# Three stages of a twelve-stage decoder kernel written out: ternary projection, gated MLP, mixture of experts

## The chip, the cores and the metric

The kernel runs on one core of a Trainium2 chip. The metric is device time in microseconds (us), the median of repeated runs. TensorE (PE) has two clock levels, 1.2 and 2.4 GHz; a granted clock of 0.50 in the profile is the lower, 1.00 the upper.

## The reference

Four decoder layers, each with attention, cross-attention and a feed-forward part, twelve stages in all, numbered 0 to 11 in the code and here. The state x is 2048 tokens by 256 (32 sequences of 64), float32, and each stage ends in a residual sum and a layer norm. The change speaks of three stages (it counts from 1, so its 6, 9 and 12 are stages 5, 8 and 11 here):

```
# stage 5, ternary projection
thr = 0.7 * mean(|w|, axis=-1);  q = +1 / 0 / -1 by w > thr, w < -thr
y = x @ (w + (q - w)).T + bias                       # 256 -> 256
# stage 8, gated MLP
gate, up = split(x @ w_gate_up.T)                    # 256 -> 2 x 1024
y = (silu(gate) * up) @ w_down.T
# stage 11, mixture of 8 experts, one per token, 256 slots each
probs = softmax(xt @ Wg);  eidx = argmax(probs);  gate = probs[eidx]
pos = place of the token in its expert;  keep = pos < 256
y = gate * keep * expert_eidx(xt) + silu(xt @ sw1) * (xt @ sw3) @ sw2
x = layernorm(x + y)                                 # in every stage
```

## The kernel before

x stays in SBUF as 16 tiles of 128 tokens (NT = 16). Each engine runs its own program, stage after stage, and all synchronisation is by semaphores that count upward. Every engine begins a stage only when all 16 tiles of the stage before are written (`L.after("x_written", 0)`), so the stages follow each other without overlap. SP loads the weights of the next stage at the start of each stage. The work of an engine is in the order of its program; nothing reorders it. All matmuls are float32; the trace has two records for one such matmul, and one for a transpose.

**Stage 4** (cross-attention, `l4_*`) is written out tile by tile with the helpers `core_*`. On VectorE (DVE) an iteration t does the residual of tile t-1, the softmax maximum and shift of t+2, the normalisation of t, then statistics and `core_write` of t-1. On PE `core_pv(t)` waits for `r_kept` of tile t-1. The change puts work behind the `core_write` of iteration 6 (L1319 to L1321) and behind PE's and ScalarE's iteration 11.

**Stage 5** (`l5_*`, L1333 to L1391) first makes the ternary weight on DVE (nine kinds of instruction on two halves), PE turns it (L1339) and ScalarE (ACT) copies it. Then a hardware loop handles two tiles per pass: ACT copies x (L202), PE transposes (L248), ACT copies out of PSUM (L255), PE multiplies (L373) and adds the bias by a matmul with one row (L375), and DVE does residual and norm with GpSimd (POOL) for the power -0.5.

**Stage 8** (`l8_*`, L3157 to L3208) is a hardware loop over four groups of four tiles. A group is copied by ACT (L3086), transposed by PE (L3094) and copied again (L3101). Then come eight steps of 128 hidden channels: `gate_up(c)` (L3169: 4 matmuls of 512 columns), ACT's Tanh (L3193), two DVE instructions that make silu times up (L3201, L3204), and `down(c-1)` (L3176: 4 matmuls of 256 columns). After the eighth step DVE does residual (L3108), statistics, and the write of x (L3125); the next group's copy waits for this.

**Stage 11** (`l11_*`, L1916 to L2154) has a loop over four groups: transpose, router logits (L1969), three chunks of gate and up for the shared expert (L1956, 12 matmuls of 512 columns), down (L1982), and the sum with x on DVE. Then DVE computes the routing (L2079 to L2109, with two PE matmuls L1987, L1988 between), POOL scatters the 16 tiles to slots in HBM (L2137), and a loop runs the eight experts in pairs: rows and weights by SP's DMAs, transposes (L1998), gate and up (L1956, 12 matmuls of 256 columns), down (L2011), a DVE copy (L2117), and a store by POOL (L2143). At the end of each pair DVE waits for both stores. POOL then gathers 16 tiles (L2148), and DVE and POOL finish tile by tile in pairs (L2126, L226 to L239). SP stores x in one DMA (L3982).

Of the kernel before, what the change touches and what calls it, by code (L numbers as in the profile page):

```python
# [21 lines left out]
TOK = B * S  # L22
# [25 lines left out]
OWN_DMA = ("gathered0", "gathered1", "gathered2", "gathered3", "scattered", "fetched", "slot_y_out0", "slot_y_out1", "ctx_loaded0", "ctx_loaded1")  # L48
# [122 lines left out]
def l5_places(m, ar):  # L171
    attn_places(m, ar)
    m.ta, m.tb, m.tern, m.ternT, m.tstat = (ar.take([m.chains, D]), ar.take([m.chains, D]), ar.take([m.chains, D]), ar.take([m.chains, D]),
                                            ar.take([m.chains, 4]))
# [1070 lines left out]
def l4_names():  # L1245
    n = core_names()
    n.update({"fill_ready": 8 * GROUPS, "fill_kept": 8 * GROUPS, "v_swapped0": 32 * GROUPS // 2, "v_swapped1": 32 * GROUPS // 2,
              })
    return n
# [9 lines left out]
def l4_pe(pe, m, L):  # L1259
# [6 lines left out]
    for t in range(-2, NT):  # L1266
# [19 lines left out]
        if t >= 0:  # L1286
            core_out(pe, m, L, t, m.w["l4_wo"])


def l4_act(act, m, L):  # L1290
    act.wait_ge(*L.after("ones_set", 1))
    for t in range(-2, NT):
        fills = quad_fills(t)
        if t == -2:
            for n in fills[0:8]:
                l4_take(act, m, L, n)
            fills = fills[8:]
        if 0 <= t + 1 < NT:
            core_pT_copy(act, m, L, t + 1)
        if t >= 0:  # L1300
            core_oT_copy(act, m, L, t)
        for n in fills:
            l4_take(act, m, L, n)
        if t + 2 < NT:
            core_exp(act, m, L, t + 2)


def l4_dve(dve, m, L):
    for t in range(-2, NT + 1):
# [16 lines left out]
def l5_names():  # L1326
    n = per_tile(*TILE, "xT_ready", "xT_kept", "y_ready")
    n.update({"abs_ready": 2, "abs_sum": 2, "thr_ready": 2, "nthr_ready": 2, "above_ready": 2, "below_ready": 2,
              "tern_ready": 2, "off_ready": 2, "ternw_ready": 2, "ternT_ready": 1, "ternT_kept": 1})
    return n  # L1330


def l5_pe(pe, m, L):  # L1333

    pe.wait_ge(*L.after("ternw_ready", 2))
    pe.wait_ge(*L.after("x_written", 0))
    for k in range(2):
        for h in range(2):
            ins = pe.transpose(m.bank(0, 0)[:, (k * 2 + h) * P:(k * 2 + h + 1) * P], m.tern[:, h, k * P:(k + 1) * P], m.ident[:])  # L1339
    ins.then_inc(L.s("ternT_ready"), 1)  # L1340
    pe.wait_ge(*L.after("ternT_kept", 1))
    with pe.Fori(0, NT // m.chains) as r:
        i = m.chains * r
        pe_xT(pe, m, L, i)
        for j in range(m.chains):
            pe.wait_ge(*L.after("xT_kept", i + j + 1))
            pe_proj(pe, m, m.proj(j)[:, 0:D], m.ternT, j, m.w["l5_b"][0:1, :]).then_inc(L.s("y_ready"), 1)


def l5_act(act, m, L):  # L1350
    act.wait_ge(*L.after("ternT_ready", 1))
    act.copy(m.ternT[:, :, :], m.bank(0, 0)[:, :].rearrange("p (k o) -> p k o", k=2)).then_inc(L.s("ternT_kept"), 1)
    with act.Fori(0, NT // m.chains) as r:
        i = m.chains * r
        act_copy_x(act, m, L, i)
        act_xT(act, m, L, i)


def l5_dve(dve, m, L):
    w = m.w["l5_w"]  # L1360
    dve.wait_ge(m.s_w[5], 16 * m.n_w[5])
    for h in range(2):
        dve.scalar_tensor_tensor(m.ta[:, h, :], w[:, h, :], -1.0, w[:, h, :], ALU.mult, ALU.max).then_inc(L.s("abs_ready"), 1)
    for h in range(2):
        dve.wait_ge(*L.after("abs_ready", h + 1))
        dve.tensor_reduce(m.tstat[:, h, 0:1], m.ta[:, h, :], AX.X, ALU.add).then_inc(L.s("abs_sum"), 1)
    for h in range(2):

        dve.wait_ge(*L.after("abs_sum", h + 1))
        dve.tensor_scalar(m.tstat[:, h, 1:2], m.tstat[:, h, 0:1], 1.0 / D, 0.7, ALU.mult, ALU.mult).then_inc(L.s("thr_ready"), 1)  # L1370
    for h in range(2):
        dve.wait_ge(*L.after("thr_ready", h + 1))
        dve.tensor_scalar(m.tstat[:, h, 2:3], m.tstat[:, h, 1:2], -1.0, None, ALU.mult).then_inc(L.s("nthr_ready"), 1)
        dve.tensor_scalar(m.ta[:, h, :], w[:, h, :], m.tstat[:, h, 1:2], None, ALU.is_gt).then_inc(L.s("above_ready"), 1)
    for h in range(2):
        dve.wait_ge(*L.after("nthr_ready", h + 1))
        dve.tensor_scalar(m.tb[:, h, :], w[:, h, :], m.tstat[:, h, 2:3], None, ALU.is_lt).then_inc(L.s("below_ready"), 1)
    for h in range(2):
        dve.wait_ge(*L.after("below_ready", h + 1))
        dve.wait_ge(*L.after("above_ready", h + 1))  # L1380
        dve.tensor_tensor(m.ta[:, h, :], m.ta[:, h, :], m.tb[:, h, :], ALU.subtract).then_inc(L.s("tern_ready"), 1)
    for h in range(2):

        dve.wait_ge(*L.after("tern_ready", h + 1))
        dve.tensor_tensor(m.ta[:, h, :], m.ta[:, h, :], w[:, h, :], ALU.subtract).then_inc(L.s("off_ready"), 1)
    for h in range(2):
        dve.wait_ge(*L.after("off_ready", h + 1))
        dve.tensor_tensor(m.tern[:, h, :], m.ta[:, h, :], w[:, h, :], ALU.add).then_inc(L.s("ternw_ready"), 1)
    with dve.Fori(0, NT // m.chains) as r:
        i = m.chains * r  # L1390
        dve_residual_norm(dve, m, L, i, "y_ready", lambda j: m.proj(j)[:, 0:D])  # L1391
# [497 lines left out]
def l11_names():  # L1889
    n = {k: NT for k in ("x_written", "r_kept", "stats_ready", "aggr_ready", "var_ready", "rstd_ready")}  # L1890
    n.update({k: GROUPS for k in ("xs_copied", "xsT_ready", "xsT_kept", "logits_ready", "logits_kept", "shared_ready",
                                  "shared_kept")})
    n.update({k: GROUPS * NC + E11 * NC for k in ("gu_ready", "tanh_ready", "silu_ready", "h_kept")})
# [3 lines left out]
    n.update({"zeros_ready": 1, "slots_zeroed": 16, "scattered": 16 * NT, "fetched": 16 * NT, "route_step": 17,  # L1897
# [4 lines left out]
def l11_places(m, ar):  # L1902
    group_places(m, ar)
    m.r, m.bn, m.stat = ar.take([2, D]), ar.take([2, 6]), ar.take([2, 16])
    m.th, m.sg, m.hT = ar.take([2, 512]), ar.take([2, 512]), ar.take([NC, 512])
# [6 lines left out]
    m.xd, m.xdT, m.ys = ar.take([2, 2, D]), ar.take([2, 2 * P]), ar.take([2, 2, D])  # L1912
# [3 lines left out]
def l11_sync(sp, m, L):  # L1916
    sp.wait_ge(*L.after("zeros_ready", 1))
# [3 lines left out]
    ring = m.w["l11_ring"]  # L1921
    slots = xd[0:TOK, :].rearrange("(e h p) d -> e p h d", h=2, p=P)
    w1, w3, w2a, w2b = (m.dram["moe8_" + n] for n in ("w1", "w3", "w2a", "w2b"))

    def expert(ap, e):
        return ap[bass.ds(e, 1)].rearrange("a p n -> (a p) n")

    def weights(j, e):
        done = L.s("expert_w%d" % j)
        sp.dma_start(ring[:, j, 0:704], expert(w1, e)).then_inc(done, 16)  # L1930
# [2253 lines left out]
```

## Time and profile before

| | us |
|---|---|
| median of 3 runs (lowest, highest) | 3086.62 (3083.37, 3091.7) |
| the profiled execution | 3094.38 |
| its span, first to last instruction | 3092.3 |
| PE busy | 2610.2 (84%) |
| DVE busy | 1824.7 (59%) |
| ACT busy, POOL busy | 1171.9, 837.5 |
| granted TensorE clock, mean | 0.901 |

How to read the rows below. A row of a window has start:end and length in us; then the busy us and the count of instructions of PE, PEld (PE's weight loads), DVE, ACT and POOL; then the granted clock, the busy share of the DMA engines, and GB/s. A row of a timeline has the start and the duration in us, engine, source line, operation, output and inputs with shapes, and the count of instructions merged in the row; in brackets stands how long the engine was idle before it, and what released it. The stages' bounds are read from the last write of x of one stage.

### The profile page before, as it was taken

What the parts mean: (1) busy time and instruction counts of PE and PEld (TensorE: products, weight loads), DVE (VectorE), ACT (ScalarE), POOL (GpSimd) and SP (SyncE); (2) the same over time, 40 slices, a digit from 0 to 9 for tenths busy, and PEclk for the clock granted to TensorE, in tenths of its full rate; (3) what the DMA queues carried; (4) which work ended last, traced back from release to release, by engine and by line L of the source; (5) the groups of instructions that cost most, each with busy time, mean ns of one, the idle gap of its engine ahead of it and who ended that gap; (6) DMA issues with size and microseconds to landing.
All of it is one profiled execution on the core that took longest, in us unless ns stands there. A gap on an engine that the chain in (4) does not pass through costs nothing.

```text
span 3092.3 us, 58221 instructions
## 1 busy us (share of the span) xinstructions
PE 2610.2 (84%) x23322; PEld 1658.5 (54%) x23322; DVE 1824.7 (59%) x3225; ACT 1171.9 (38%) x1980; POOL 837.5 (27%) x913
## 2 busy tenths in 40 slices
PE   7868489888977999999999979999877889787581
PEld 4546267565644566666666654544444456565361
DVE  3765434683534899998999944555433246581223
ACT  4454200443512666666666630111211135561010
POOL 1343200210111565666665520000000012130203
PEclk9878679998957999999999989999989899797796
DMA  2010820000002333333333330000000010001031
GB/s 81 2 34 11 228 62 15 17 17 19 17 7 93 114 107 108 105 104 104 109 109 105 92 108 6 1 3 1 1 18 0 0 41 18 20 3 56 34 125 61
DMA packets 101486, 166.41 MB, mean 54 GB/s; under 512 B 23090, under 2 KB 54548, under 8 KB 99988
## 3 DMA queue, kind: packets, MB, share of 16 engines
q1 hardware_dynamic: 98292, 153.98, 16.9%
q0 software_dynamic: 2944, 8.92, 0.9%
q8 instruction: 179, 2.93, 0.4%
q14 instruction: 71, 0.58, 0.1%
HBM read 144.63 MB, written 11.53 MB: 51 GB/s over the span
## 4 chain that ended last, share of the span: by engine, by line
PE 63%; issue 11%; DVE 10%; ACT 4%; DMA 3%; POOL 3%; SPq 1%; DVEq 0%; POOLq 0%; ACTq 0%
PE banks L2387 7%; PE banks L2347 7%; PE banks L2342 7%; PE banks L2768 5%; PE banks L1713 4%; PE banks L1956 3%; PE banks L2782 3%; PE banks L2376 2%; PE banks L3504 2%; PE banks L2834 2%; PE banks L2362 2%; PE banks L3468 2%; PE banks L3488 2%; PE banks L3453 1%; PE banks L373 1%
## 5 line engine op out<-in xcount | busy, mean ns | idle before, releaser
L2481 DVE SCALAR_TENSOR_TENSOR work<-banks,weights,work 128x496 f32<-128x496 f32 (+2 forms) x408 | 297.8, 732 | 68.9 <-ACT work L2440 48.4
L2387 PE MATMUL banks<-work 128*128 128x256 f32 x1024 | 248.6, 386 | 1.0 <-DVE work L2570 1.0
L2347 PE MATMUL banks<-work,weights 128*128 128x512 f32 x512 | 242.6, 596 | 3.4 <-ACT work L2445 3.4
L2342 PE MATMUL banks<-work,weights 128*128 128x512 f32 x512 | 242.8, 597 | 0.1
L2624 POOL TENSOR_TENSOR work<-work 128x512 f32<-128x512 f32 x128 | 184.2, 1439 | 139.1 <-PE banks L2376 137.2
L2635 POOL TENSOR_TENSOR work<-work 128x512 f32<-128x512 f32 x124 | 170.7, 1377 | 116.1 <-ACT work L2460 116.0
L2387 PEld LDWEIGHTS banks<-work 128*128 128x128 f32 x1024 | 184.3, 190 | 26.0 <-issue 1.0
L2968 DVE TENSOR_TENSOR work<-banks,weights 128x1024 f32<-128x1024 f32 x96 | 116.7, 1222 | 124.0 <-PE banks L2768 124.0
L2347 PEld LDWEIGHTS banks<-work,weights 128*128 128x128 f32 x512 | 98.0, 192 | 127.3 <-issue 123.2
L2607 POOL TENSOR_TENSOR work<-work 128x512 f32<-128x512 f32 x128 | 144.6, 1130 | 55.4 <-DMA work<-decay_rows 55.2
L2440 ACT ACTIVATE work<-banks,weights 128x512 f32<-128x512 f32 x128 | 98.9, 772 | 134.2 <-PE banks L2342 134.1
L2529 DVE TENSOR_SCALAR work<-work 128x512 f32<-128x512 f32 x128 | 138.6, 1083 | 2.5 <-POOL work L2607 2.5
L2342 PEld LDWEIGHTS banks<-work,weights 128*128 128x128 f32 x512 | 97.2, 191 | 70.3 <-issue 64.0
L2570 DVE TENSOR_TENSOR work<-work 128x512 f32<-128x512 f32 x128 | 128.8, 1006 | 4.4
L3519 ACT COPY work<-banks 128x1024 f32<-128x1024 f32 x64 | 64.7, 1012 | 171.7 <-PE banks L3468 171.7
L3588 POOL TENSOR_SCALAR work<-work 128x1 f32<-128x1 f32 x96 | 21.4, 223 | 396.2 <-DVE work L3577 396.2
L3169 PE MATMUL banks<-work,weights 128*128 128x512 f32 x256 | 124.2, 633 | 4.7 <-ACT work L3101 4.7
L3539 DVE TENSOR_REDUCE work<-banks 128x16 f32<-128x1024 f32 x64 | 78.2, 1221 | 71.3 <-PE banks L3460 64.6
L3072 POOL TENSOR_TENSOR work<-work,mhalf 128x1 f32<-128x1 f32 x16 | 8.8, 552 | 403.8 <-DVE work L3006 403.8
L2561 DVE SCALAR_TENSOR_TENSOR work<-work,weights,banks 128x256 f32<-128x256 f32 x256 | 110.8, 473 | 9.9 <-PE banks L2376 1.4
L1713 PE MATMUL banks<-work 128*128 128x256 f32 x512 | 113.6, 386 | 3.0 <-DVE work L1823 3.0
L1956 PE MATMUL banks<-work,weights 128*128 128x256 f32 (+3 forms) x288 | 97.4, 498 | 15.7 <-DVE work L2052 9.7
(459 smaller groups left out, 5469.2 us busy)
## 6 DMA issues: line engine op xcount, KB each, us to landing
weights<-in_mamba_in SPq DMA_DIRECT2D x128, 258.5 KB, 3.2
work<-decay_rows SPq DMA_DIRECT2D x256, 128.0 KB, 2.9
weights<-in_mamba_out SPq DMA_DIRECT2D x128, 129.0 KB, 2.1
work<-in_moe_w1v SPq DMA_DIRECT2D x12, 768.0 KB, 13.6
weights<-in_moe_w SPq DMA_DIRECT2D x16, 352.0 KB, 3.7
work<-in_moe_w SPq DMA_DIRECT2D x12, 384.0 KB, 15.4
work<-work SPq DMA_DIRECT2D x16, 272.0 KB, 4.0
work<-work SPq DMA_DIRECT2D x32, 68.0 KB, 2.1
```

The costliest lines, as they stand in the source:

```text
L1713: ins = pe.matmul(m.flat(T % 8)[:, 0:D], m.big[:, T % 2, q * P:(q + 1) * P], m.yw[:, q, :], start=(q == 0), stop=(q == NS - 1))
L1956: ins = pe.matmul(m.flat(2 * side + c % 2)[0:rows, 0:width], w[:, k, at:at + rows], moving[:, k, :], start=(k == 0), stop=(k == 1))
L2342: ins = pe.matmul(X, ring[:, 0, k, :], m.xsT[:, k, g, :], start=(k == 0), stop=(k == 1))
L2347: ins = pe.matmul(G, ring[:, 1, k, :], m.xsT[:, k, g, :], start=(k == 0), stop=(k == 1))
L2387: ins = pe.matmul(m.flat(6 + t // 2)[:, (t % 2) * D:(t % 2 + 1) * D], of_tile(m.h4[:, n % 4, :], t), m.wos[:, n % 2, :], start=(c == 0 and ...
L2481: ins = dve.scalar_tensor_tensor(y3[:, :, shift:S], x3[:, :, 0:S - shift], tap[:, 3 - shift:4 - shift], y3[:, :, shift:S], ALU.mult, ALU.add)
L2529: dve.tensor_scalar(m.ed[:, n % 8, :], m.ed[:, n % 8, :], 0.0, None, ALU.min).then_inc(L.s("capped"), 1)
L2570: dve.tensor_tensor(m.h4[:, n % 4, :], m.h2, m.g2[:, n % 5, :], ALU.mult).then_inc(L.s("hid4_kept"), 1)
L2607: pool.tensor_tensor(m.ed[:, n % 8, :].rearrange("p (t e i) -> p t e i", t=4, e=2), m.rows[:, n % 4, :].rearrange("p (t e i) -> p t e i", ...
L2624: pool.tensor_tensor(m.sx[:, n % 3, :].rearrange("p (t e i) -> p t e i", t=4, e=2), m.ed[:, n % 8, :].rearrange("p (t e i) -> p t e i", t= ...
L2635: pool.tensor_tensor(acc, acc, m.sq[:, n % 2, :], ALU.add).then_inc(L.s("sq_summed"), 1)
L2768: ins = pe.matmul(m.flat(n % 2), m.weff[:, kk, 6 * (q % 4) + k, :], m.xsT[q // 4 % 2][:, kk, :], start=(kk == 0), stop=(kk == 1))
```

## The change

- **Stage 5**: the ternary weight is made in stage 4 (DVE at iteration 6, PE and ACT at iteration 11) and kept beside the stage's weights. The stage itself goes by groups of four tiles, written out, with x transposed in place (no ACT copy of x), two PSUM pairs for the transposes and two for the products, residual of four tiles in one DVE instruction, and the write of group g-1 behind the statistics of group g.
- **Stage 8**: the 32 steps are written out as one chain. `turn` of the next group stands between steps (after steps 1, 3, 5), silu is ACT's own function, one DVE product instead of two instructions, and residual, statistics and write of a group stand among the steps of the next.
- **Stage 11**: all transposes and logits first; the routing on DVE stands beside the first shared group; two shared groups come before the experts and two after; rows of expert e+1 are transposed in the middle of expert e; y is stored by SP with no wait by pairs; the gather signals by quads; the sums go tile by tile with the write one tile behind. Silu is ACT's own function here too.
- The result is stored in four DMAs, one for each quad of tiles.

The core of the diff (the bodies of stage 5's ternary work are the same instructions with the two halves merged where the operation allows):

```
 def l4_pe:    # behind core_out
+        if t == 11:
+            pe.wait_ge(*L.after("ternw_ready", 1))
+            pe.wait_ge(*L.after("fill_kept", 8 * GROUPS))
+            ... 4 transposes into m.flat(4), then_inc("ternT_ready")
 def l4_act:   # behind core_exp
+        if t == 11:
+            act.wait_ge(*L.after("ternT_ready", 1)); act.copy(m.next.w["l5_ternT"], ...)
 def l4_dve:   # behind core_write(t - 1)
+        if t == 6:
+            l5_ternary(dve, m.next, L)
 def l5_pe:
+    turn(0)
+    turn(1)
+    for g in range(GROUPS):
+        product(g)            # 4 x (2 matmuls + 1 of one row, 256 columns); waits xsT_kept, r_kept(g-2)
+        if g + 2 < GROUPS:
+            turn(g + 2)       # 8 transposes
 def l8_pe:
+    turn(0)
+    for n in range(GROUPS * FI):
+        gate_up(n)
+        if n >= 1:
+            down(n - 1)
+        if n in (1, 3, 5):
+            turn(n // 2 + 1)
+    down(GROUPS * FI - 1)
 def l8_act:
-            act.activation(m.th[:, c % 2, :], m.flat(c % 2), ACT.Tanh, scale=0.5)
+        act.activation(m.sg[:, n % 2, :], m.flat(n % 2), ACT.Silu)
 def l8_dve:
+    for n in range(GROUPS * FI):
+        dve.tensor_tensor(m.hT[:, n % 2, :], m.sg[:, n % 2, :], m.flat(2 + n % 2), ALU.mult)
+        if n >= FI:   # n % FI == 0: quad_residual, 1: quad_stats, 3: quad_write of the group before
 def l11_pe:
+    turn(0); turn(1)
+    for g in range(GROUPS):
+        logits(g)
+        if g + 2 < GROUPS:
+            turn(g + 2)
+    pe.wait_ge(*L.after("logits_kept", GROUPS))
+    for g in range(SHARED_FIRST):       # SHARED_FIRST = 2
+        shared(g)                       # places() behind chunk 1 of group 0
+    slot_rows(0)
+    for e in range(E11):
+        expert(e)                       # gate/up, slot_rows(e + 1), down
+    for g in range(SHARED_FIRST, GROUPS):
+        shared(g)                       # the first of them waits slot_y_kept(8)
 def l11_dve:
+    experts_of_tokens(); hidden(0, 0, 512); hidden(0, 1, 512)
+    slots_of_tokens(); hidden(0, 2, 512); shared_sum(0)
+    ... hidden x3 and shared_sum of group 1; the experts; hidden of groups 2, 3
+    for T in range(8): combine(T)
+    shared_sum(GROUPS - 1)
+    for T in range(8, NT): combine(T)
 def l11_sync:
+    for e in range(E11):
+        if e + 2 < E11:
+            wait slot_x_T(e); rows(e + 2); wait slot_y_ready(e); weights(e + 2)
+        wait slot_y_kept(e); sp.dma_start(y_out[e], m.ys[:, e % 2])
```

## Rows read from the trace of the kernel before

**Rows 1.** Windows, one row each for stages 5, 8 and 11.

```profile
872.65:945.45 72.80, 59.79 (x132) 32.45 (x132) 26.87 (x106) 12.11 (x33) 9.21 (x16) 0.50 0.03 7
2284.13:2503.10 218.97, 183.64 (x544) 105.68 (x544) 62.60 (x136) 27.58 (x44) 4.04 (x4) 0.91 0.02 6
2794.35:3092.30 297.95, 167.79 (x612) 119.17 (x612) 75.80 (x215) 30.55 (x61) 45.84 (x56) 0.75 0.22 71
```

**Rows 2.** Timeline of stage 8, two steps.

```profile
2304.32 3.60 PE L3169 MATMUL banks<-work,weights 128*128 128x512 f32 x8
...
2308.59 0.69 DVE L3201 SCALAR_TENSOR_TENSOR work<-work,banks 128x512 f32<-128x512 f32 x1 [3.75 <-ACT work L3193]
...
2309.49 3.60 PE L3169 MATMUL banks<-work,weights 128*128 128x512 f32 x8
```

**Rows 3.** Timeline of stage 8, the boundary between two groups.

```profile
2332.72 1.42 DVE L3108 TENSOR_TENSOR work<-banks,work 128x256 f32<-128x256 f32 x4 [2.09 <-PE banks L3176]
...
2337.32 1.38 DVE L3125 TENSOR_SCALAR x<-work 128x256 f32 x4 [1.25 <-POOL work L3132]
...
2343.06 3.78 PE L3169 MATMUL banks<-work,weights 128*128 128x512 f32 x4 [1.16 <-ACT work L3101]
```

**Rows 4.** Windows of stage 8, after that boundary.

```profile
2343.00:2348.00 5.00, 4.94 (x6) 2.19 (x7) 0.00 (x0) 0.01 (x1) 0.00 (x0) 0.52 0.00 0
```

**Rows 5.** Timeline of stage 10, eight transposes at the high clock.

```profile
2707.53 1.09 PE L3256 MATMUL banks<-ident,work 128*128 128x128 f32 x8
```

**Rows 6.** Timeline of stage 5: ternary work, then products.

```profile
872.67 0.76 DVE L1363 SCALAR_TENSOR_TENSOR work<-weights 128x256 f32<-128x256 f32 x2
...
880.83 2.07 PE L373 MATMUL banks<-work 128*128 128x256 f32 x4
...
882.83 1.22 PE L375 MATMUL banks<-weights,ones_row 1*128 1x256 f32 x2
...
938.82 2.08 PE L373 MATMUL banks<-work 128*128 128x256 f32 x4
```

**Rows 7.** Timeline of stage 4, the tile at which the ternary work is put.

```profile
805.90 0.41 DVE L3582 TENSOR_SCALAR x<-work 128x256 f32<-128x256 f32 x1 [1.00 <-POOL work L3590]
...
807.43 1.07 PE L3488 MATMUL banks<-work 64*64 64x17 f32 x64
```

**Rows 8.** Windows of stage 4.

```profile
760.00:772.00 12.00, 12.00 (x119) 7.54 (x118) 3.11 (x7) 3.41 (x5) 0.79 (x2) 0.57 0.20 48
```

**Rows 9.** Timeline of stage 11, the first shared group.

```profile
2798.74 3.58 PE L1969 MATMUL banks<-weights,work 128*128 128x8 f32 x16 [1.16 <-ACT work L3101]
...
2802.17 12.04 PE L1956 MATMUL banks<-work,weights 128*128 128x512 f32 x24
```

**Rows 10.** Timeline of stage 11, routing and scatter.

```profile
2906.27 0.79 PE L1987 MATMUL banks<-work,weights 128*128 128x128 f32 x2 [5.42 <-DVE work L2093]
...
2910.34 1.11 POOL L2137 DMA_INDIRECT slot_x<-x,work  x1 [116.04 <-DVE work L2109]
...
2929.50 0.96 POOL L2137 DMA_INDIRECT slot_x<-x,work  x1 [0.30 <-issue]
...
2934.61 1.11 PE L1998 MATMUL banks<-ident,work 128*128 128x128 f32 x4 [27.12 <-DMA work<-slot_x]
```

**Rows 11.** Timeline of stage 11, two experts.

```profile
2948.29 5.44 PE L1956 MATMUL banks<-work,weights 128*128 128x256 f32 x24 [0.75 <-ACT work L2036]
...
2953.57 2.75 PE L2011 MATMUL banks<-weights,work 128*128 128x256 f32 x12
...
2971.93 5.44 PE L1956 MATMUL banks<-work,weights 128*128 128x256 f32 x24 [0.75 <-ACT work L2036]
```

**Rows 12.** Windows of stage 11, the sums over all tiles.

```profile
3052.70:3084.35 31.65, 0.00 (x0) 0.00 (x0) 22.41 (x88) 0.00 (x0) 9.15 (x16) 0.50 0.00 0
```

**Rows 13.** DMA issues of stage 11: KB each, median us from issue to landing.

```profile
out_x<-x SPq DMA_DIRECT2D x1, 2048.0 KB, 7.5
```

**Rows 14.** Groups of ScalarE, whole span: count, busy us, mean ns, idle before.

```profile
L2445 ACT ACT_TABLE_LOAD x32 | 41.1, 1283 | 0.6
```

More of the change, by code:

```diff
@@ new lines, in l5_pe, with product @@
+    w = m.w
+    def product(g):
+        at = 4 + 2 * (g % 2)
+        pe.wait_ge(*L.after("xsT_kept", g + 1))
+        if g >= 2:
+            pe.wait_ge(*L.after("r_kept", g - 1))
+        for q in range(4):
+            out = m.flat(at + q // 2)[:, (q % 2) * D:(q % 2 + 1) * D]
+            for k in range(2):
+                pe.matmul(out, m.xsT[:, g, k, q * P:(q + 1) * P], w["l5_ternT"][:, k, :], start=(k == 0), stop=False)
+            ins = pe.matmul(out, m.ones_row[0:1, :], w["l5_b"][0:1, :], start=False, stop=True)
+        ins.then_inc(L.s("y_ready"), 1)
@@ L1963, in l11_pe, with turn, logits @@
     pe.wait_ge(m.s_w[11], 16 * m.n_w[11])
-    with pe.Fori(0, GROUPS) as g:
-        pe_group_T(pe, m, L, g, [m.flat(6), m.flat(7)])
+    def turn(g):
+        if g >= 2:
+            pe.wait_ge(*L.after("xsT_kept", g - 1))
+        for h in range(2):
+            for q in range(4):
+                ins = pe.transpose(m.flat(4 + 2 * (g % 2) + h)[:, q * P:(q + 1) * P], m.x[:, 4 * g + q, h * P:(h + 1) * P], m.ident[:])
+        ins.then_inc(L.s("xsT_ready"), 1)
+    def logits(g):
         pe.wait_ge(*L.after("xsT_kept", g + 1))
@@ L2024, in l11_act @@
         for c in range(NC):
             rows = CHUNKS[c][1]
-            act.wait_ge(*L.after("gu_ready", NC * g + c + 1))
-            act.activation(m.th[0:rows, c % 2, :], m.flat(c % 2)[0:rows, :], ACT.Tanh, scale=0.5).then_inc(L.s("tanh_ready"), 1)
-        act.wait_ge(*L.after("shared_kept", g + 1))
+            pe.wait_ge(*L.after("h_kept", n0 + c + 1))
+            for h in range(2):
+                ins = pe.matmul(m.flat(4 + e % 2)[:, h * D:(h + 1) * D], m.hT[0:rows, c, h * P:(h + 1) * P],
+                                ring[0:rows, 1408 + c * D:1408 + (c + 1) * D], start=(c == 0 and h == 0),
+                                stop=(c == NC - 1), skip_group_check=True)
@@ L2056, in l11_dve, with take_rows @@
+    def take_rows(e):
+        act.wait_ge(*L.after("slot_x_T", e + 1))
+        act.copy(m.xdT[:, e % 2].rearrange("p k t -> p (k t)"), m.flat(6 + e % 2)).then_inc(L.s("slot_xT_kept"), 1)
+    take_rows(0)
+    for e in range(E11):
+        hidden(l11_block("expert", e), 2 * P)
+        if e + 1 < E11:
+            take_rows(e + 1)
+    for g in range(SHARED_FIRST, GROUPS):
+        hidden(l11_block("shared", g), 512)
 def l11_dve(dve, m, L):
@@ new lines, in l11_dve @@
+    hidden(0, 2, 512)
+    shared_sum(0)
+    for g in range(1, SHARED_FIRST):
+        for c in range(NC):
+            hidden(l11_block("shared", g), c, 512)
+        shared_sum(g)
+    for e in range(E11):
+        for c in range(NC):
+            hidden(l11_block("expert", e), c, 2 * P)
+        dve.wait_ge(*L.after("slot_y_ready", e + 1))
+        if e >= 2:
+            dve.wait_ge(*L.after("slot_y_out%d" % (e % 2), 16 * (e // 2)))
+        dve.tensor_copy(m.ys[:, e % 2].rearrange("p h d -> p (h d)"), m.flat(4 + e % 2)).then_inc(L.s("slot_y_kept"), 1)
@@ L2131, in l11_pool @@
+    for g in range(SHARED_FIRST, GROUPS):
+        for c in range(NC):
+            hidden(l11_block("shared", g), c, 512)
+        if g < GROUPS - 1:
+            shared_sum(g)
+    for T in range(8):
+        combine(T)
+    shared_sum(GROUPS - 1)
+    for T in range(8, NT):
+        combine(T)
+    core_write(dve, m, L, NT - 1)
 def l11_pool(pool, m, L):
```

576 lines of the change are left out of this document (314 added, 262 removed).

## The prediction

> **What bounds the kernel now.** First I cut the span into stages (windows by stage) and looked only at those that the change touches. Stages 5, 8 and 11 take 72.8, 219.0 and 298.0 us [rows 1]. They are serial: no engine enters a stage before x of the last one is complete, so what a stage saves comes off the end, us for us. In each the reader should compare busy time with length. PE is busy 60 of 73, 184 of 219 and 168 of 298 us, DVE and ACT far less. So PE bounds stages 5 and 8, and in stage 11 PE has 130 us of holes. The last number of interest is the granted clock: 0.50 in stage 5 throughout, 0.91 in 8, 0.75 in 11.
>
> Then the timeline inside each stage. In stage 8 one step lasts 5.17 us (start to start), PE has no hole in it, and DVE idles 3.75 us of it before each pair of its 0.69 us instructions [rows 2]. Between two groups PE stands from about 2332.7, when residual begins, to 2343.06: residual, statistics, power, write, copy, transposes, copy, 10.4 us, of which the transposes are PE's only work [rows 3]. Then it runs at the low clock for 5 us (0.52 in that window [rows 4]; four records take 3.78 us against 3.60 for eight). Eight steps (41.4) + 10.4 + about 3.0 = 54.8, four times 219: the sum closes. In stage 11 the holes are one wait of 27.1 us for routing and scatter [rows 10], about 3.6 us per expert, and the end, where PE has nothing from 3028 on.
>
> **Stage 8.** New length, by PE: first turn and copy 2.3; 32 steps x 5.17 = 165.4 [rows 2]; one cold start, 2.5, and the last product not covered, 0.5 [rows 4]; three further turns in the chain, at 1.09 each [rows 5], 3.2; then residual to write, as now from 2332.72 to 2338.70, 6.0 [rows 3]. Sum 180, gain 39. The new Silu costs what Tanh did if ACT is not late; ACT and DVE need under 2.1 us of a step of 5.17, the copy and the residual about 1 us more in some steps, so they stay hidden, and dropping one DVE instruction is worth nothing. The statistics (2.2) and the write (1.4) fit in DVE's 3.75 of idle time plus 0.7. If that cover were gone, a step would be late by at most 1 us, eight times: 8 us, one end. The other end is no cold start, 2.5 better.
>
> **ACT's function table.** The trace has table loads of 1.283 us each [rows 14], none in stages 7 end to 11 now, since one table serves Exp and Tanh there. With Silu there are three more: in stage 8 (hidden behind the second gate and up), in stage 9's first Exp (nothing covers it: +1.3), and in stage 11 (DVE's second product waits for PE longer than that). So +1.3, with ends 0 and 3.9. The Trainium skill ("ScalarE: Activation LUTs", section on what ACT_TABLE_LOAD costs) speaks against this edit: it has the same 1283 ns and adds a drain of 1380 ns, about 2.66 us for each switch. By the page the exposed part would be 2.7 us instead. The trace shows no such second part between a load and the activation after it in stage 6, so the page would move the forecast by 1.4 us at most.
>
> **Stages 4 and 5.** The ternary work leaves stage 5: DVE starts it at 872.67 and the first product starts at 880.83 [rows 6]. Products then go at one tile in 3.15 us (2.00 for two full matmuls, 1.15 for the one-row matmul), a pair in (938.82 - 880.83 - 3.15) / 7 = 7.83 us [rows 6], all at the low clock. New: a group is 4 x 3.15 + eight transposes, 1.97 at the low clock (twice the 1.09 of [rows 5]) = 14.6, four groups 58.4, then the end of a group of four as in stage 8, 6.2, and 0.3 to start: 64.9. Gain 7.9. Here is the choice on which most hangs: does the clock rise? PE will be without holes, against holes of about 0.9 us in 7.83 now. But now too it multiplies 6.3 us on end with the same mix of full and one-row matmuls, eight times, and the granted clock is 0.50 in all of it; in stage 8 it rose after 5 us of full matmuls [rows 4]. So I take low. At the high clock 58.4 becomes about 36 (8 us cold, the rest halved): 22 us better.
>
> In stage 4 DVE gets about 5.0 us of ternary work behind the write of tile 5 (805.90 [rows 7]). Queued behind it is the residual of tile 6, and PE's product of tile 7, at 807.43 [rows 7], waits for that residual, which now ends at 806.6. So 0.8 of the 5.0 is slack and PE stands 4.2 us. After such a stop the low clock is likely, and this stage can work 12 us without a hole at 0.57 [rows 8], so another 0 to 6; I take 4. The turn and copy of the ternary weight add 0.8. Stage 4: +9, with ends 5 and 11. Together the two stages lose 1.1.
>
> **Stage 11**, from its start T. Four turns at 1.97 and four logits at 3.58 [rows 9], all cold: T+22.6. First shared group: chunk 0 cold 5.0, chunk 1 3.4 (12.04 for the three [rows 9], 3.43 each when warm), the two place matmuls 0.7: T+31.7. They wait for the first part of the routing, which PE sees as at most 5.4 us [rows 10] from T+22.7: covered. Chunk 2, 3.4, and down, 5.3 (twice the 2.75 of [rows 11]), then the second shared group 15.5: T+55.9. Meanwhile DVE does the products of chunks 0 and 1 (T+32.6) and the second part of the routing, 3.3: T+35.9; POOL starts 0.9 later; first to last scatter 19.2, last scatter to the first transpose of rows 5.1 [rows 10]: T+61.1. PE stands 5.2 us, then 1.9 for transposes and copy, and 2.6 for a cold expert. Of the 27.1 us wait, 5.2 is left.
>
> Experts: gate and up 5.2 (5.44 less pipelining), down 2.6 [rows 11], four transposes 0.5 in the middle: 8.3 each, against (2971.93 - 2948.29) / 2 = 11.8 now [rows 11]. Eight end at T+131. Wait for the last copy 0.9, two shared groups 31: T+163. Behind them lie the last store and the gather (16 x 1.26 + 6, ends at about T+158): hidden, with 5 us to spare. DVE starts the sums 4 us before PE ends. They have 22.4 us of DVE work in 31.7 [rows 12]; with the write one tile behind I take 25.6, between these two, + the fourth shared sum 1.4 + the last power 1.5: T+187. The store of 2 MB lands in 7.5 now [rows 13]; only a quarter is left at the end, 1.9 to 7.5, I take 4: T+191. Gain 298 - 191 = 107.
>
> **Sum.** 39 + 107 - 1 - 1.3 = 144 from the 3094.4 of the profiled execution (3092.3 of span, 2.1 around it) gives 2951. That execution is 7.8 above the median of 3086.6, so the median should be 2943.
>
> **The rivals.**
> - Stage 5 warms up: for it, PE loses its last holes; against it, the eight stretches above. 2943 - 22 = 2921.
> - The experts stay at their pace, because weights, rows and the y store now share SP's queue. Four weight transfers (1056 KB), rows and y must pass in 8.3 us instead of 11.8. Against it: now they land while DVE waits for the store of a pair. The eight would cost 8 x 3.5 = 28: 2971. The same size comes out if the routing is not covered (20 to 22 us of the wait come back).
> - Slower: the clock in stage 8. The chain now has transposes in it, and if PE were granted the low clock a step would be 10.3 us; all 32 would cost 165 more, the stage 345 instead of 219, the kernel 3108. It decides from 28 of the 32 steps on (144 / 5.17). Nothing but the 5 us after a stop [rows 4] shows the low clock there.
> - The change does not do what it says: the sums or shared groups do not hide the gather, or written-out code stalls the engines. Worth 10 to 20 us: about 2960.
>
> **How the numbers follow.** My case 0.60, 2930 to 2958 by the ends above; warm stage 5 0.18; experts or routing as slow as now 0.13; the small failures 0.07; slower 0.02. The range 2914 to 2974 takes in the first three with their spread. 0.3% is 9 us, about what can be told from no change, so the time is faster by more with 0.97, the same with 0.01, slower with 0.02.
>
> **What would show it.** Stage 8 about 180 us at a clock near 0.98, with no hole above 1 us on PE after the first group; stage 5 about 65 at 0.50; stage 4 about 9 longer; in stage 11 a wait for rows of about 5 us, experts at 8.3, sums at 1.6 a tile. The prediction is wrong if stage 5 shows 1.00, if gate and up waits for weights, or if stage 4 takes the stop without losing clock.

## The result, and the profile after

| | before | after |
|---|---|---|
| median us (lowest, highest), four runs each | 3089.15 (3083.37, 3091.7) | 2907.83 (2902.51, 2916.96) |
| profiled execution, its span | 3094.38, 3092.3 | 2906.39, 2904.5 |
| granted clock, mean | 0.901 | 0.931 |

The ratio of the times is 0.9419, 95% interval 0.939 to 0.9447. The forecast was 2943 with a range from 2914 to 2974: the sign was right, the kernel is 35 us faster than forecast, and the time lies 6 us below the range. The median of before in this table has one run more than the 3086.62 from which the forecast was made.

By windows, stages 4, 5, 6 to 7, 8, 9 to 10 and 11 of the kernel after (columns as in [rows 1], which has three of them before; bounds are the last writes of x):

```profile
719.00:874.99 155.99, 130.46 (x1877) 86.71 (x1876) 75.06 (x144) 69.01 (x105) 15.36 (x35) 0.90 0.07 18
874.99:912.97 37.98, 31.87 (x128) 20.35 (x128) 17.94 (x56) 4.05 (x4) 4.75 (x4) 0.90 0.05 14
912.97:2251.43 1338.46, 1266.45 (x9428) 759.09 (x9428) 993.21 (x1406) 619.20 (x964) 517.03 (x424) 0.97 0.25 73
2251.43:2429.23 177.80, 170.76 (x544) 101.15 (x544) 39.71 (x88) 24.44 (x37) 4.05 (x4) 0.99 0.02 8
2429.23:2720.78 291.55, 246.94 (x4326) 168.63 (x4326) 190.29 (x326) 164.40 (x293) 80.49 (x129) 0.90 0.08 22
2720.78:2904.50 183.72, 150.97 (x612) 111.76 (x612) 57.55 (x155) 27.36 (x54) 47.84 (x64) 0.87 0.36 116
```

The first window begins 3.1 us before stage 4's true start (722.11). Set against the forecast's own terms:

| gain, us | predicted | measured | difference |
|---|---|---|---|
| stages 0 to 3, untouched | 0 | -2.7 | -2.7 |
| stage 4 (153.2 to 152.9) | -9 | 0.3 | 9.3 |
| stage 5 (72.8 to 38.0) | 7.9 | 34.8 | 26.9 |
| stages 6, 7 | 0 | 0.2 | 0.2 |
| stage 8 (219.0 to 177.8) | 39 | 41.2 | 2.2 |
| stages 9, 10 | -1.3 | -0.3 | 1.0 |
| stage 11 (298.0 to 183.7) | 107 | 114.3 | 7.3 |
| sum | 143.6 | 187.8 | 44.2 |

The miss at the median is 35 and not 44, because the forecast took 7.8 off for the profiled execution of before, while that of after lies 1.4 below its own median.

**Stage 5** holds most of the miss. PE's timeline (columns as in [rows 6]) at its start, and its third turn:

```profile
875.04 3.44 PE L3948 MATMUL banks<-ident,x 128*128 128x128 f32 x16 [2.61 <-DVE x L3648]
878.32 1.03 PE L1351 MATMUL banks<-weights,work 128*128 128x256 f32 x4
879.28 0.69 PE L1352 MATMUL banks<-weights,ones_row 1*128 1x256 f32 x2
...
892.53 1.09 PE L3948 MATMUL banks<-ident,x 128*128 128x128 f32 x8
```

Two turns stand on end: sixteen transposes in 3.44 us, at or near the low clock (eight take 1.09 us at the high one [rows 5]). The first product behind them is already at the high clock: 1.03 us for two full matmuls where [rows 6] have 2.07, and 0.69 for the one-row matmul where they have 1.22. It stays so to the last product. The same kernel in a later execution:

```profile
876.13 3.67 PE L3948 MATMUL banks<-ident,x 128*128 128x128 f32 x16 [2.61 <-DVE x L3648]
879.60 1.91 PE L1351 MATMUL banks<-weights,work 128*128 128x256 f32 x4
881.44 0.73 PE L1352 MATMUL banks<-weights,ones_row 1*128 1x256 f32 x2
```

Here the first product is still almost wholly at the low clock and the one-row matmul behind it is not: the clock is up some 5 us after the start, and the stage takes 39.1 instead of 38.0.

**Stage 8**, one step in its middle and the write of the group before, which lies beside it:

```profile
2313.15 3.60 PE L3223 MATMUL banks<-work,weights 128*128 128x512 f32 x8
...
2317.42 0.69 DVE L3262 TENSOR_TENSOR work<-work,banks 128x512 f32<-128x512 f32 x1 [4.47 <-ACT work L3254]
2318.02 1.38 DVE L3983 TENSOR_SCALAR x<-work 128x256 f32<-128x256 f32 x4
...
2318.31 3.60 PE L3223 MATMUL banks<-work,weights 128*128 128x512 f32 x8
```

Start to start it is 5.16 us, as in [rows 2]. The write that PE waited for in [rows 3] now stands while PE works, and DVE was idle 4.47 us before its product.

**Stage 4**, where DVE's ternary work was put (PE's timeline at the stop):

```profile
810.46 1.90 PE L3554 MATMUL banks<-work 64*64 64x17 f32 x64 [4.19 <-DVE work L3631]
```

PE stands 4.19 us (4.2 was forecast) and comes back at the low clock: the product that took 1.07 in [rows 7] takes 1.90. Two tiles that took 14.6 us take 22.0. Yet the stage as a whole is no longer than before. In this execution it has the high clock in stretches where the other had the low one:

```profile
760.00:772.00 12.00, 10.85 (x214) 8.51 (x207) 6.78 (x12) 6.88 (x11) 0.79 (x2) 1.00 0.20 48
856.00:872.00 16.00, 10.96 (x250) 8.28 (x242) 8.08 (x20) 3.90 (x6) 2.37 (x6) 0.98 0.01 2
```

The first is the stretch of [rows 8], 0.57 before. The second was at 0.51 before.

**Stage 11**, PE at the start; POOL's first and last scatter; PE's wait for the first rows, its first two experts:

```profile
2720.82 3.67 PE L1959 MATMUL banks<-ident,x 128*128 128x128 f32 x16 [6.16 <-POOL x L3756]
2724.29 2.06 PE L1966 MATMUL banks<-weights,work 128*128 128x8 f32 x16
2726.21 1.07 PE L1959 MATMUL banks<-ident,x 128*128 128x128 f32 x8
...
2729.44 1.95 PE L1959 MATMUL banks<-ident,x 128*128 128x128 f32 x8
...
2751.69 1.11 POOL L2195 DMA_INDIRECT slot_x<-x,work  x1 [30.93 <-DVE work L2142]
...
2770.82 0.96 POOL L2195 DMA_INDIRECT slot_x<-x,work  x1 [0.31 <-issue]
...
2775.84 1.08 PE L2003 MATMUL banks<-ident,work 128*128 128x128 f32 x4 [4.15 <-DMA work<-slot_x]
2777.59 7.98 PE L1945 MATMUL banks<-work,weights 128*128 128x256 f32 x24 [0.68 <-ACT work L2074]
...
2788.44 5.35 PE L1945 MATMUL banks<-work,weights 128*128 128x256 f32 x24
```

From the first scatter to the last it is 19.1 us (19.2 in [rows 10]). The wait is 4.15 (27.12 in [rows 10], 5.2 forecast), the experts come each 8.2 us (8.3 forecast), and the first one is cold, 7.98 against 5.35. At the end of the stage, DVE's sums go one tile in 1.57 us, and x leaves in four transfers (KB each, median us):

```profile
2878.14 0.48 DVE L2149 SCALAR_TENSOR_TENSOR work<-work 128x256 f32<-128x256 f32 x1
...
2879.71 0.48 DVE L2149 SCALAR_TENSOR_TENSOR work<-work 128x256 f32<-128x256 f32 x1
```

```profile
out_x<-x SPq DMA_DIRECT2D x4, 512.0 KB, 2.9
```

**ACT's function table**, at the switch back in stage 9:

```profile
2448.31 1.57 ACT L1478 ACTIVATE work<-banks,sb_c_hmask_q 128x256 f32<-128x256 f32 x4
2449.90 1.28 ACT L3578 ACT_TABLE_LOAD   x1
2451.19 1.06 ACT L3578 ACTIVATE work<-work 128x1024 f32<-128x1024 f32 x1
```

The load starts 0.02 us after the work ahead of it ends, and the activation 0.01 us after the load. Stages 9 and 10 together are 0.3 us longer; stage 9, which has this load, is 1.2 us shorter (153.6 against 154.8).

### The profile page after: what moved, and what is told of

It reads as the page before. It is cut to its first block, busy times and chain, and to the rows that moved or that the text cites. A ratio compares the mean times of both kernels' runs of the same rounds, so it can differ in the third digit from the quotient of the medians.

```text
span 2904.5 us, 57252 instructions
## 1 busy us (share of the span) xinstructions
PE 2552.1 (88%) x23322; PEld 1635.9 (56%) x23322; DVE 1778.1 (61%) x3078; ACT 1158.8 (40%) x1939; POOL 834.3 (29%) x909
## 4 chain that ended last, share of the span: by engine, by line
PE 71%; DVE 10%; issue 4%; ACT 3%; DMA 2%; POOL 2%; SPq 1%; DVEq 0%; POOLq 0%; ACTq 0%
PE banks L2438 8%; PE banks L2398 7%; PE banks L2393 7%; PE banks L2819 5%; PE banks L1701 4%; PE banks L3223 4%; PE banks L2833 3%; PE banks L1945 3%; PE banks L2427 2%; PE banks L2885 2%; PE banks L3570 2%; PE banks L2413 2%; PE banks L3233 2%; PE banks L3534 2%; PE banks L3554 2%
## 5 line engine op out<-in xcount | busy, mean ns | idle before, releaser
L2398 PE MATMUL banks<-work,weights 128*128 128x512 f32 x512 | 242.2, 596 | 3.3 <-ACT work L2496 3.3
L2393 PE MATMUL banks<-work,weights 128*128 128x512 f32 x512 | 242.6, 596 | 0.1
L3223 PE MATMUL banks<-work,weights 128*128 128x512 f32 x256 | 116.7, 600 | 1.2 <-ACT work L3954 1.2
L2496 ACT ACTIVATE work<-banks 128x512 f32<-128x512 f32 x128 | 76.4, 597 | 86.5 <-PE banks L2398 86.2
```

Source lines behind the costliest of these rows:

```text
L2393: ins = pe.matmul(X, ring[:, 0, k, :], m.xsT[:, k, g, :], start=(k == 0), stop=(k == 1))
L2398: ins = pe.matmul(G, ring[:, 1, k, :], m.xsT[:, k, g, :], start=(k == 0), stop=(k == 1))
L3223: ins = pe.matmul(m.flat(2 * side + n % 2), w["l8_gu"][:, k, side * 1024 + c * P:side * 1024 + (c + 1) * P], m.xsT[:, g, k, :], start=(k = ...
```

## The experiments

Stage lengths below are from the last write of x of one stage to that of the next, in the profiled execution. Time is the median where there are several runs; the first four kernels and the two with spare transposes ran once each.

**Which feature of stage 5 kept its clock low before?** My forecast reasoned that products with one-row matmuls do not raise the clock; the rival cause is PE's stops of about 0.9 us in each pair of tiles. The first experiment takes the one-row matmuls, the bias, out of the kernel before.

```
-pe_proj(pe, m, m.proj(j)[:, 0:D], m.ternT, j, m.w["l5_b"][0:1, :]).then_inc(L.s("y_ready"), 1)
+pe_proj(pe, m, m.proj(j)[:, 0:D], m.ternT, j).then_inc(L.s("y_ready"), 1)
```

> The kernel before, with the bias of stage 5 left out (its one-row matmul is gone, the rest of the pair loop stays, so the output lacks the bias). If the mix of full and one-row matmuls kept the clock low, only full matmuls remain in the products and the granted clock of stage 5 rises: the stage shortens from 72.8 to below 50 us. If the stops of PE between the pairs kept it low, it stays at 0.50 and the stage only loses its sixteen one-row matmuls of 1.15 us: about 54 us.

Time 3066.1 against 3082.84 of before. Stage 5 takes 42.6 us. Windows of it:

```profile
886.00:890.00 4.00, 3.43 (x9) 2.84 (x10) 2.33 (x10) 1.41 (x4) 1.16 (x2) 0.50 0.00 0
890.00:894.00 4.00, 2.95 (x14) 1.93 (x12) 2.37 (x11) 1.10 (x4) 1.15 (x2) 0.98 0.00 0
```

The clock is up from about 890, behind two pairs between which PE stopped for 0.71 us (0.52 before), and then holds with stops of 0.8 to 1.1 us and PE busy only 2.95 of 4 us. So these stops alone did not hold it down; with the one-row matmuls gone it rose.

**What raised it in the kernel after?** There PE does turn, turn, product. The next kernel has turn, product, turn, product, so that no two turns stand together and one stop of 1.1 us for ACT's copy stands between each turn and its product. Both features change at once here.

```
     turn(0)
-    turn(1)
     for g in range(GROUPS):
         product(g)
-        if g + 2 < GROUPS:
-            turn(g + 2)
+        if g + 1 < GROUPS:
+            turn(g + 1)
```

> The kernel after, with only the order of PE changed in stage 5: turn, product, turn, product, so that PE stops for the copy (about 1.1 us) between each turn and its product, and the stage starts with 2 us of transposes and a stop instead of 3.4 us without one. If PE's products raise the clock by themselves once nothing stops them, it rises inside the first product (12.6 us at the low clock) and the stage takes 42 to 50 us. If the two turns in a row raised it and the mixed products only held it, it stays at 0.50 and the stage takes about 69 us (4 x 15.7 and the end of 6).

```profile
878.85 2.08 PE L1351 MATMUL banks<-weights,work 128*128 128x256 f32 x4 [1.16 <-ACT work L3953]
...
891.47 1.97 PE L3947 MATMUL banks<-ident,x 128*128 128x128 f32 x8
```

Stage 5 takes 69.0 us at 0.50 throughout; time 2939.56. PE works without a stop from 878.85 through four products and a turn to 893.4, and the clock does not rise. So what I read from [rows 6], that four such products in a row (12.6 us) do not raise it, was right, and it was not what decided.

To see whether the transposes do it, this kernel got sixteen spare transposes of x ahead of its first turn; and the kernel before got the same sixteen between the copy of its ternary weight and its loop over pairs.

```
+    for n in range(16):
+        pe.transpose(m.flat(6)[:, 0:P], m.x[:, 0, 0:P], m.ident[:])
     turn(0)
```

> The changed kernel with stage 5's PE order turn, product, turn, product (69.0 us at 0.50 when it ran), and 16 spare transposes of x without a stop ahead of the first turn. Theory (two turns on end raise the clock and the products hold it, full or with one-row matmuls): the clock is 1.00 before or in the first product and holds at least until the first wait for a copy; stage 5 takes 42 to 58 us. Rival (the order of the products matters, not the transposes ahead of them): the clock stays at 0.50 and stage 5 takes about 72 us, the 69 of that order and 3.5 for the spare work.

Stage 5 takes 65.4 us (72.6 had it stayed low); time 2939.16. PE:

```profile
878.11 3.67 PE L1361 MATMUL banks<-ident,x 128*128 128x128 f32 x16 [2.60 <-DVE x L3649]
881.58 1.92 PE L3949 MATMUL banks<-ident,x 128*128 128x128 f32 x8
884.65 1.13 PE L1351 MATMUL banks<-weights,work 128*128 128x256 f32 x4 [1.16 <-ACT work L3955]
...
893.59 1.84 PE L1351 MATMUL banks<-weights,work 128*128 128x256 f32 x4 [1.10 <-ACT work L3955]
```

The first product is at the high clock (1.13), where the same order without the spare work had 2.08. The turn behind the spare transposes was still at the low one (1.92), so nothing but transposes and one stop stood ahead of the rise. After the second stop of 1.1 us the clock falls and never returns. The length misses the 42 to 58 expected: the rise was right, that it would hold was not.

> The kernel before, with 16 spare transposes without a stop in stage 5 between the copy of the ternary weight and the loop over pairs (+1.8 to 3.5 us by itself). Theory (the transposes without a stop raise the clock, and in the old loop the stops of about 0.9 us and the one-row matmuls let it fall again): the clock is 1.00 in the first pair at least; stage 5 takes between 50 and 70 us against 72.8, depending on how long it holds. If the clock holds through the stage, it is about 52 and the grouping of four had no part in the gain of stage 5 but its first two turns. Rival (the old loop is cold whatever stands ahead of it): 0.50 throughout, about 76 us.

```profile
875.11 3.68 PE L1343 MATMUL banks<-ident,x 128*128 128x128 f32 x16 [0.73 <-ACT work L1354]
...
879.68 1.72 PE L373 MATMUL banks<-work 128*128 128x256 f32 x4
...
881.95 1.13 PE L373 MATMUL banks<-work 128*128 128x256 f32 x4
...
894.54 0.69 PE L248 MATMUL banks<-ident,work 128*128 128x128 f32 x2 [0.77 <-ACT work L202]
```

The old loop too gets the high clock, in its first product (1.72, still mostly low, then 1.13), keeps it for three pairs through two stops of 0.77 us, and loses it at the third, at 894. Stage 5 takes 67.6 us, spare work included, against 72.8; time 3087.42, within the runs of before.

**What keeps it high?** Next, the kernel after with PE made to wait for DVE's residual after each product (a stop of 1.3 to 1.4 us), and the kernel after with the old pair loop in stage 5 (the ternary work stays in stage 4).

```
         product(g)
+        pe.wait_ge(*L.after("r_kept", g + 1))
```

> The kernel after, with PE made to wait for the residual of each group before it goes on in stage 5: a stop of about 1.4 us behind each product, while the two turns in a row at the start stay. If stops of that size let the clock fall, stage 5 shows 0.50 for a good part and takes over 50 us. If the clock, once high, stands them, the stage takes 38.0 plus three stops of 1.4, about 42 us, at a clock of 0.90.

```profile
889.60 1.97 PE L3949 MATMUL banks<-ident,x 128*128 128x128 f32 x8 [1.39 <-DVE work L3962]
891.36 1.74 PE L1351 MATMUL banks<-weights,work 128*128 128x256 f32 x4
893.04 0.69 PE L1352 MATMUL banks<-weights,ones_row 1*128 1x256 f32 x2
...
910.47 2.07 PE L1351 MATMUL banks<-weights,work 128*128 128x256 f32 x4 [1.32 <-DVE work L3962]
```

Stage 5 takes 52.2 us, time 2927.61. The clock falls at each stop. Behind the first two stops stands one turn of eight transposes and, without a stop, its product: the clock is back within the first two matmuls of it (1.74 instead of 2.08, and 1.61 the second time), some 3 us after the stop. Behind the third stop stands no turn, and it does not come back in 12.6 us. So one turn is enough here, where the product follows it at once and the clock had been high until the stop.

> The kernel after, with stage 5's old pair loop on PE, ACT, DVE and POOL, and the ternary work left where the change put it, in stage 4. Both theories of the clock have the loop at 0.50: stage 5 takes 72.8 less the 7.0 of its ternary start, 65 to 66 us. If it shows the high clock instead, it was the ternary start on DVE, with PE stopped, that kept the stage low, and neither the stops nor the mix.

Stage 5 takes 64.5 us at 0.53, time 2939.65. It is not low throughout:

```profile
928.00:932.00 4.00, 3.24 (x13) 1.50 (x11) 1.87 (x5) 0.89 (x3) 0.00 (x0) 0.93 0.00 0
```

For 3.4 us around 930 the clock is high, with no transposes in a row ahead of it, and then low again. With the old loop put back and the ternary work still in stage 4, 26.5 of the 34.8 us are gone.

**What does the ternary work cost in stage 4?** Its nine kinds of instruction go one to an iteration, 2 to 10, instead of all behind iteration 6. The kernel after ran again beside it, and a third kernel has the spread work and, in stage 11, four spare matmuls of 512 columns in PE's wait for the first rows.

```
-        if t == 6:
-            l5_ternary(dve, m.next, L)
+        if 2 <= t <= 10:
+            l5_ternary(dve, m.next, L, t - 2)   # one of nine steps
```

> The changed kernel once more, as the measure for the three that follow. 2908 us, stage 5 at 38 us if two turns in a row always raise the clock; if that was a matter of the moment, one execution in some should show stage 5 between 45 and 65 us.

> The changed kernel with the nine steps of ternary work on DVE spread over iterations 2 to 10 of stage 4, one behind each write, instead of all behind the write of tile 5. No step is longer than the 0.8 us of slack, so PE's stop of 4.2 us and the slow tile behind it go: 7 us less than the changed kernel, about 2901. If the stop's cost was made good by the later clock of stage 4, the gain is 0 to 3 us.

> As the spread kernel, and in stage 11 four spare matmuls of 512 columns (3.4 us) on PE while it waits 4.15 us for the rows of the first expert. They compute nothing that is used. If the low clock of the first expert (7.98 us of gate and up against 5.35) comes of that wait, it is gone: 2.6 us less than the spread kernel. If the wait has no part in it, or the spare matmuls delay the rows, no change.

| | median us | ratio to before | stage 4 | stage 5 | stage 11 |
|---|---|---|---|---|---|
| after, again | 2915.27 | 0.9418 (0.9395 to 0.9441) | 155.0 | 39.1 | 184.1 |
| spread | 2907.15 | 0.9395 (0.9375 to 0.9416) | 145.6 | 38.0 | 188.6 |
| spread, spare matmuls | 2902.35 | 0.9392 (0.9374 to 0.9409) | 145.5 | 37.9 | 180.8 |

With the work spread, stage 4 took 145.6 and 145.5. With the burst it took between 152.9 and 158.5 in eight kernels, mean 155.1; without any of it (before, and three of these experiments) between 147.2 and 153.2, mean 151.0. So the burst costs about 4 us on the mean, spreading it costs nothing that can be seen, and one pair of traces (mine, 153.2 and 152.9) can tell neither, since the stage's stretches of low clock move by more. How much of the 145.6 and 145.5 is the spreading stays open: they lie below every kernel without any ternary work, and in the same two traces stage 3, whose code is the same everywhere, takes 182 us against 184 to 190 in all others. With the spare matmuls the first expert runs warm:

```profile
2762.45 0.66 PE L2003 MATMUL banks<-ident,work 128*128 128x128 f32 x4 [0.82 <-DMA work<-slot_x]
2763.78 5.45 PE L1945 MATMUL banks<-work,weights 128*128 128x256 f32 x24 [0.68 <-ACT work L2076]
```

It takes 5.45 against 7.98 (8.42 in the spread kernel without them), and the transposes before it 0.66 against 1.08. Of the 7.8 us between the two spread kernels in stage 11 only about 3.4 are this; the rest stands ahead of the spare matmuls, where the clock rose early in one and not in the other:

```profile
2718.20 3.42 PE L1966 MATMUL banks<-weights,work 128*128 128x8 f32 x16
```

This is the spread kernel's first group of logits, at the low clock throughout (2.06 in the kernel after; the one with spare matmuls had 1.91). Both kernels' medians are below those of the kernel after in the same series, the last by 0.4%; the intervals of the ratios still overlap, so a gain over it is likely and not shown. Both beat the kernel before.

**Is moving the ternary work what brings it?** The work goes back to the start of stage 5, the groups of four stay.

```
-        if t == 6:
-            l5_ternary(dve, m.next, L)       # in l4_dve; the turn and copy of t == 11 too
 def l5_dve(dve, m, L):
+    l5_ternary(dve, m, L)
```

> The changed kernel with the ternary work (nine DVE steps, four transposes, the copy) back at the start of stage 5, the groups of four kept. Theory (the whole gain of stages 4 and 5 is the clock, and moving the ternary work is worth nothing): stage 4 shortens by 7 to 9 us to about 146 as with the spread steps, stage 5 grows by the 7.9 us that the ternary work and its copy took before, to about 46, clock 1.00 soon after the two turns; total within 0.3% of the changed kernel, ratio to the kernel before 0.940 to 0.945. Rival (moving it is what brings the warm clock, since PE then comes into stage 5 without having stood): stage 5 is back at 0.50 and takes 38 + 8 + about 27 = 73 us, total about 25 us above the changed kernel, ratio about 0.950.

Ratio to before 0.9443 (0.942 to 0.9466), median 2915.12. Stage 5 takes 47.7 us:

```profile
877.43 1.26 PE L1338 MATMUL banks<-weights,work 128*128 128x256 f32 x4 [0.68 <-ACT weights L1365]
...
889.23 1.97 PE L3945 MATMUL banks<-ident,x 128*128 128x128 f32 x8
890.99 1.50 PE L1338 MATMUL banks<-weights,work 128*128 128x256 f32 x4
892.42 0.69 PE L1339 MATMUL banks<-weights,ones_row 1*128 1x256 f32 x2
```

The clock rose right behind the two turns, at 874.9, and the stops for the ternary weight (1.47 and 0.68 us) cost it again, but behind the third turn it came back at about 892 and stayed. So the warm stage 5 does not need the ternary work moved. Stage 4, expected at 146, took 153.1, no less than with the burst in the kernel after. In the ratios the move is worth 0.0025, some 8 us, with intervals that overlap.

**Native Silu.** Tanh and two DVE instructions back in stage 8.

> The changed kernel with Tanh and the two DVE instructions back in stage 8. My account has the instruction that Silu saves hidden behind PE: stage 8 stays at 178 us within 1, and the table load in stage 9 goes, worth 0 to 1.3 us. If DVE or ACT had become the bound with the residual among the steps, stage 8 grows by 5 us or more.

Ratio 0.9424 (0.9409 to 0.9438) against 0.9418, median 2915.32 against 2915.27; stage 8 takes 178.5 instead of 177.8. Dropping a DVE instruction there was indeed worth nothing that the time shows. The load in stage 9 is gone in this kernel, and the stage takes 154.6, not less than the 153.6 with it.

**The wait for routing.** In stage 11, one shared group ahead of the experts instead of two (`SHARED_FIRST = 1`).

> The changed kernel with one group of the shared expert ahead of the experts in stage 11 instead of two; the other three come behind them. Theory (the wait for routing and scatter is a chain of DVE, POOL and DMA of fixed length, and each group ahead of the experts hides its own 15.5 us of it): PE's wait for the first rows grows from 4.15 to about 19.7 us, PE ends 15.5 later, the rest is as it was, total +15.5 us, ratio to the changed kernel about 1.005. Rival (DVE's second part of the routing stands behind its products of the shared groups, so with fewer of them it is done sooner, or the third group at the end hides more of the sums and of the last store): under +8 us.

```profile
2777.16 1.12 PE L2003 MATMUL banks<-ident,work 128*128 128x128 f32 x4 [19.75 <-DMA work<-slot_x]
```

The wait is 19.75, as the sum gave; stage 11 takes 199.4, 15.7 more than in the kernel after; median 2924.26, ratio to before 0.9472 (0.9447 to 0.9497). The group that was moved had hidden its own length of the routing chain, us for us.

## Why the prediction was wrong in size and right in kind

**The step that failed: "So I take low".** It is the choice for stage 5's clock, and it carries 26.9 of the 44.2 us. The rival "stage 5 warms up" came true, with a chance of 0.18. Two readings led there. "Now too it multiplies 6.3 us on end with the same mix, eight times" was sound: the order turn, product, turn stays at 0.50 with 14.6 us on end. But what differed in the new order was not how long the products run. It was the turns ahead of them, sixteen transposes in 3.4 us, with a product behind them at once and no stop after that. I priced turns at 1.97 each and never asked what they do to the clock, although stage 8's rise in [rows 4] had told me that the kind of work matters. With sixteen transposes in a row ahead, spare ones or two turns, stage 5 reached the high clock in all ten traces that had them, 3 to 6 us after the first; without them it stayed low in the kernel before and in the order turn and product, and the old pair loop in the new kernel had it once, for 3.4 us, some 50 us into the stage. With the one-row matmuls left out it rose without any transposes in a row. The products with one-row matmuls did not raise it in 12.6 us on end, but held it for 28 us while PE did not stop; with stops of 0.8 to 1.4 us between them it was lost after three pairs, at the second stop or at the first. So neither cause that I weighed, one-row matmuls or stops, is the whole of it: with stops and no one-row matmuls the clock rose, with one-row matmuls and no stops it held, with both it was lost or did not come, but for the 3.4 us above.

The Trainium skill ("TensorE: Matmul & The Clock Gate", Part 4, PE-mode transpose) says that the high clock does not engage for transposes, with durations measured for bf16. The traces here disagree for float32: the first product after sixteen transposes took 1.03 us in the kernel after, and 1.13 where spare ones and a turn stood ahead of it, against 2.08 without them. The moment differs, though: in four other traces with the two turns the first product still took 1.91 or 1.92.

**Even that rival was too dear.** It gave stage 5 about 43 us; 38.0 is measured. Two things made the 5 us. The "about 36" does not follow from its own terms: 8 us cold and half of the other 50.4 are 33.2, which gives a stage of 40 and a gain of 25, not 22. And it allowed 8 us of cold work behind the start, where the clock was up after 3.4, worth 2.3 more. With stage 5 at 38.0 and all else as forecast the median would have been 2916, still inside the range; stages 4, 8 and 11, together 18.8 us better than forecast, took it out.

**Stage 4: +9, a term mis-sized.** The stop of 4.2 us was right (4.19), and the cold stretch behind it too (7.4 us more over two tiles, with the stop). What was wrong is to add it to the length of one execution: the stage lies between 147.2 and 153.2 us with no such work in it. The mean cost is about 4, and in this pair 0, which is luck of the two executions.

**Stage 11: 107 forecast, 114.3 measured.** Turns and logits ended at T+17.3, not T+22.6. 3.2 us of this are stage 5's reason: I took all of them as cold, and behind the first two turns the clock rose (third turn 1.07) before the 8-column logits lost it again (fourth 1.95). The other 2 are the sum's own: its terms were too dear, for wholly cold, as in five of the experiments' kernels, they ended at T+20.4. Slots, scatter, rows and experts follow with that lead of 5 to 6 us, PE ends at T+157 instead of T+163. The sums and the store were as forecast: 1.57 a tile for 1.6, and 3.8 for 4 after the last write. The gather, due at T+158 against the sums' start at T+159, ended some 3 us before that start. The rival of experts at their old pace did not come: 8.2 us each, no wait for weights. The early rise is itself a matter of the execution: in the eleven kernels with this stage's new code it came in six and not in five, and of those with two shared groups ahead and no spare matmuls the stage took 183.4 to 184.2 us with it and 187.5 to 188.9 without. In the second case the gain would have been 109 to 111.

**Stage 8: 39 forecast, 41.2 measured.** The chain of 5.16 us steps has no stop, at 0.99; the slower case, a low clock there, did not come.

**Function table: +1.3, ends 0 and 3.9.** Stages 9 and 10 together grew by 0.3, but stage 9 alone, where the exposed load stands with its 1.28 us, took 153.5 to 153.7 us in nine traces with it and 154.8 in a tenth, against 154.6 to 154.8 in the four without. So no cost of the load shows; what hides it, no run tells. The Trainium skill ("ScalarE: Activation LUTs", What ACT_TABLE_LOAD costs) adds a drain of 1380 ns to each switch; the trace has 0.02 us ahead of this load and 0.01 behind it, and does not agree.

**What stays open.** It cannot be told whether transposes as such raise the clock, or something that they share with other stretches, nor how many it takes. The order turn, product, turn differs from the changed kernel in two features, and none of the runs changes only one: one turn with its product right behind it was enough twice in the kernel with a stop for each group, while one turn, a stop of 1.1 us and the product never was. In the kernel with the ternary work in stage 5 the clock rose 14.6 us after the last stop, in a product right behind a turn. And why sixteen transposes bring it in every stage 5 but only in six of eleven stages 11, where 8-column logits follow them, no run tells.

## What to carry to other kernels

When a reordering changes what TensorE does at the start of a stage, or closes its small stops, price the stage at both clock levels and give the two cases like chances, unless a row shows this very sequence. That the same mix is cold now does not say how it runs with other work ahead of it. In a stage that lives by small stops, put extra work for another engine in pieces that fit its idle time, and compare several executions, since stretches of low clock move by more than the work costs.

## What the hardware showed that was not expected

Sixteen float32 transposes in a row (3.4 to 3.7 us) were followed by the high clock in all ten stages 5 that had them: in the kernel after and both spread kernels within the transposes (the first product took 1.03 or 1.04 us), in the others up to 6 us after the first of them. The same in stage 11, with 8-column logits behind, brought it in six of eleven. Matmuls with one row, in a mix that did not raise the clock in 12.6 us, kept it for 28 us once it was high. In a wait of 4 us, four spare matmuls of 512 columns made the 7.98 us of an expert 5.45. And the kernel after varies more from run to run than the one before (2899.17 to 2918.02 in one series, against 3088.96 to 3096.27); the traces show stretches of low clock that come and go between executions, such as the first 20 us of stage 11.
